# A decoder of twelve sublayers: the last step of its token-wise layer norms moved from VectorE to ScalarE, in pairs of tiles

## The chip, the core and the metric

The kernel runs on one core of one Trainium2 chip. The metric is the device time of one execution in microseconds (us), the median of several runs of the whole program. Every time below is of the whole decoder unless a stage is named.

## What is computed

The reference is a decoder of four layers with three sublayers each (a token mixer, a cross attention, a feed-forward or mixture of experts). All data are f32, the activations are 2 x 1024 tokens of 256 channels. After each of the twelve sublayers comes the same step, a residual add and a layer norm over the channels without gain or bias:

```python
def _layernorm(x, axis=-1, eps=1e-05):
    m = jnp.mean(x, axis=axis, keepdims=True)
    v = jnp.var(x, axis=axis, keepdims=True)
    return (x - m) / jnp.sqrt(v + eps)
...
    x = _layernorm(x + _L0_attn_ref(x, ...), axis=-1)
    x = _layernorm(x + _L0_xattn_ref(x, ctx_768, ...), axis=-1)
    x = _layernorm(x + _L0_ffn_ref(x, ...), axis=-1)
    ...
    x = _layernorm(x + _L3_ffn_ref(x, L3_ffn_W1, L3_ffn_b1, L3_ffn_W2, L3_ffn_b2), axis=-1)
    return x
```

The change touches only how these twelve norms are computed.

## The kernel before, in words

The 2048 tokens are 16 tiles of 128 (TT = 16), one token per partition. The residual stream is held twice: `xr` with tokens on the partitions (128 x 16 x 256) and `xT` with channels on the partitions. Sublayers run one after another, each in blocks that end with a barrier of all engines. Inside a block every engine runs its own list of instructions in order, and waits on semaphores that others raise; nothing is reordered.

`TokenNorm` (lines 223 to 275) is the common end of the twelve sublayers. For tile t: VectorE adds sublayer output and residual into z (`add`), takes `bn_stats` (L251) and `bn_aggr` (L247, mean and variance), adds eps (L254) and takes the reciprocal of the variance (L259); ScalarE takes the root (`root`, L263); VectorE computes (z - mean) * root into `xr` (`norm`, L239); TensorE transposes the tile in two halves (`turn`, L274); ScalarE copies the transposes to `xT` (`take`, L267). VectorE's loop is skewed by hand: its step t holds add(t), bn_aggr(t-1), bn_stats(t), eps(t-1), norm(t-2), reciprocal(t-1). z is a ring of 4 tiles. `turn(t)` on TensorE waits for norm(t) and for take(t-2), since two PSUM banks are used for the transposes.

Who calls it:
- `project_norm` (L304): L0x, L1a, L1x, L2a, L2x, L3a, L3x. TensorE makes product t (four MATMUL instructions of 256 columns with an output matrix, L326; two transposes in L2x, L324), then turn(t - AHEAD) with AHEAD 3; ScalarE does root(t), take(t-3). L0x, L1x, L2a and L3x also add an output bias to `xr` on VectorE (L335), two tiles ahead. In L1a (AHEAD 8) ScalarE first applies Silu to the product (`squash`, L358), four tiles at a time, whose function table must be loaded in place of the root's, and back.
- `mlp_norm` (L372): L0a_o (Gelu, three hidden tiles) and L3f (Relu, eight hidden tiles, the last sublayer, which stores `xr` with SyncE and needs no transposes). TensorE's step t holds some `up` products (L394) for the next group of four tiles, `down(t)` (L403), turn(t-3). ScalarE's step t holds the activations of those ups (`hide`, L423), root(t-1), take(t-4). For Gelu the three hides of a group all stand at the group's first step; for Relu two stand at each step. Down products of a group wait until all hides of the group are done.
- `collect_norm` (L1990): L0f and L2f, whose add gathers rows with DMAs that GpSimd issues.
- L1f_ln (L1526), where z is complete ahead of the norm, so there is no add.

Step t of ScalarE in `project_norm`, and the waits of `turn`:

```python
                    if t < TT:
                        tail.root(act, t)
                    if t >= BEHIND:
                        tail.take(act, t - BEHIND)
...
        pe.wait_ge(self.normed, t + 1)
        if t >= 2:
            pe.wait_ge(self.taken, t - 1)
```

Of the kernel before, what the change touches and what calls it, by code (L numbers as in the profile page):

```python
# [15 lines left out]
P = 128  # L16
# [205 lines left out]

class TokenNorm:


    def __init__(self, k, sb, sem, turns=None, z=None):
        self.k, self.turns = k, turns
        ring = sb("z", [P, 4, C]) if z is None else None
        self.z = (lambda t: ring[:, t % 4, :]) if z is None else z
        self.ringed = z is None  # L230
        self.stats, self.mean_var, self.line = sb("stats", [P, TT, 6]), sb("mean_var", [P, TT, 2]), sb("line", [P, TT, 2])
        self.added, self.counted, self.averaged, self.lifted, self.inverted, self.rooted, self.normed, self.turned, self.taken = (sem(n) for n in (
            "added", "counted", "averaged", "lifted", "inverted", "rooted", "normed", "turned", "taken"))

    def vector(self, dve, add, eps=1e-5):

        def norm(t):
            dve.wait_ge(self.rooted, t + 1)
            dve.tensor_scalar(self.k.xr[:, t, :], self.z(t), self.mean_var[:, t, 0:1], self.line[:, t, 1:2], ALU.subtract, ALU.mult).then_inc(self.normed, 1)  # L239
        for t in range(TT + 2):  # L240
            if t < TT and add is not None:
                if self.ringed and t >= 4:
                    dve.wait_ge(self.normed, t - 3)
                add(dve, t, self.z(t)).then_inc(self.added, 1)
            if 1 <= t <= TT:
                dve.wait_ge(self.counted, t)
                dve.bn_aggr(self.mean_var[:, t - 1, :], self.stats[:, t - 1, :]).then_inc(self.averaged, 1)  # L247
            if t < TT:
# [3 lines left out]
            if 1 <= t <= TT:  # L252
                dve.wait_ge(self.averaged, t)
                dve.tensor_scalar(self.line[:, t - 1, 0:1], self.mean_var[:, t - 1, 1:2], eps, None, ALU.add).then_inc(self.lifted, 1)  # L254
            if t >= 2:
                norm(t - 2)
            if 1 <= t <= TT:
                dve.wait_ge(self.lifted, t)
                dve.reciprocal(self.line[:, t - 1, 0:1], self.line[:, t - 1, 0:1]).then_inc(self.inverted, 1)  # L259

    def root(self, act, t):
        act.wait_ge(self.inverted, t + 1)
        act.activation(self.line[:, t, 1:2], self.line[:, t, 0:1], ACT.Sqrt).then_inc(self.rooted, 1)  # L263
# [2780 lines left out]
```

## Time and profile before

| | us |
|---|---|
| median of 3 runs (6753.08 to 6760.66) | 6754.23 |
| the profiled execution, its own time | 6757.58 |
| its span in the trace | 6755.8 |
| TensorE busy in the span | 4114.7 (61%) |
| VectorE busy | 3345.7 (50%) |
| ScalarE busy | 1252.7 (19%) |
| mean granted TensorE clock | 0.763 of full speed |

A row of the timeline names the start in us from the beginning of the span, the duration, the engine, the line of the kernel, the operation, what it writes and reads, and in brackets how long the engine had been idle and what released it. DVE is VectorE, ACT ScalarE, PE TensorE's matmuls and PEld its weight loads. Instructions that follow each other on one engine overlap a little, so a duration is longer than the distance of two starts.

### The profile page before, as it was taken

The numbers are of one execution on the slowest core, as the hardware profiler recorded it, in microseconds if no ns is written. First come the engines' busy times: TensorE is split into PE (matmuls) and PEld (weight loads), VectorE is DVE, ScalarE is ACT, GpSimd is POOL, SyncE is SP. The second block draws the span as 40 slices with busy tenths as digits, with TensorE's granted clock in tenths as the row PEclk, the third lists the DMA queues.
The fourth block names the chain that finished last, engine by engine and source line by source line (L and its number), as shares of the span: only waits on it lengthen the run. The fifth ranks groups of instructions, "written<-read, shape, count | busy, mean of one in ns | idle before, by whom it ended". The sixth has DMA issues, their size and how long they took to land. (4 is left out here: it accounts for less than half of the span.)

```text
span 6755.8 us, 68180 instructions
## 1 busy us (share of the span) xinstructions
PE 4114.7 (61%) x19210; PEld 2933.8 (43%) x19212; DVE 3345.7 (50%) x10647; ACT 1252.7 (19%) x3661; POOL 996.9 (15%) x828
## 2 busy tenths in 40 slices
PE   4531110011148849966987773697995759977897
PEld 1210000000026738844875661484453527844675
DVE  1249999999944521133655566552001144444443
ACT  1100000000023302222001444341110104412231
POOL 0012122122102220011330220130002202200000
PEclk7865555555577969977666895696897879988999
DMA  1021101111000034420000000000002300000000
GB/s 53 33 66 30 30 19 26 30 30 30 16 21 13 4 120 175 175 90 7 0 7 13 5 5 15 8 0 6 31 0 105 91 18 4 4 12 2 1 0 26
DMA packets 234545, 223.01 MB, mean 33 GB/s; under 512 B 178688, under 2 KB 212873, under 8 KB 229706
## 3 DMA queue, kind: packets, MB, share of 16 engines
q1 hardware_dynamic: 220106, 120.82, 6.5%
q0 software_dynamic: 14208, 99.63, 4.2%
q8 instruction: 81, 1.33, 0.1%
q14 instruction: 150, 1.23, 0.1%
HBM read 177.40 MB, written 42.99 MB: 33 GB/s over the span
## 5 line engine op out<-in xcount | busy, mean ns | idle before, releaser
L2830 PE MATMUL psum<-L0s_read,L0s_pick 128*32 128x512 f32 x256 | 147.7, 743 | 1337.9 <-POOL L0s_read L2808 1337.9
L2830 PEld LDWEIGHTS psum<-L0s_read,L0s_pick 128*32 128x32 f32 x256 | 32.5, 133 | 1453.1 <-issue 1453.1
L2862 DVE TENSOR_TENSOR L0s_t<-L0s_hist,L0s_jin 128x64 f32<-128x64 f32 x1024 | 317.0, 310 | 90.4 <-POOL L0s_add L2799 28.1
L2863 DVE TENSOR_TENSOR L0s_t<-L0s_hist,L0s_jin 128x64 f32<-128x64 f32 x1024 | 316.5, 309 | 0.0
L1940 PE MATMUL psum<-L0f_xc,L0f_w 128*128 128x256 f32 x1344 | 300.6, 382 | 8.3 <-DMA L0f_w<-in_L_ffn_experts,L0f_experts 8.3
L2869 DVE TENSOR_TENSOR L0s_t<-L0s_jin,L0s_ts 128x64 f32<-128x64 f32 x1024 | 299.2, 292 | 0.0
L2842 ACT ACTIVATE L0s_out<-psum 32x512 f32<-32x512 f32 x32 | 18.8, 586 | 1508.3 <-PE psum L2830 1508.3
L2799 POOL TENSOR_TENSOR L0s_add<-L0s_jin,L0s_kin 128x1024 f32<-128x1024 f32 x64 | 157.9, 2497 | 852.9 <-DMA L0s_kin<-L0a_rows_r 852.9
L1940 PEld LDWEIGHTS psum<-L0f_xc,L0f_w 128*128 128x128 f32 x1344 | 255.7, 192 | 42.6 <-issue 8.7
L2871 DVE TENSOR_TENSOR L0s_hist<-L0s_t 128x64 f32<-128x64 f32 x1024 | 256.6, 251 | 35.3
L2867 DVE TENSOR_TENSOR L0s_t<-L0s_t,L0s_add 128x64 f32<-128x64 f32 x1024 | 270.8, 264 | 0.0
L1982 DVE TENSOR_TENSOR L0f_inner_h<-psum,L0f_gated 128x256 f32<-128x256 f32 x168 | 71.4, 425 | 365.4 <-ACT L0f_gated L1960 365.3
L2519 PE MATMUL psum<-L1a_pick,L1a_qk 128*128 128x8 f32 x1088 | 206.3, 335 | 47.5 <-POOL L1a_qk L2498 47.5
L2808 POOL TENSOR_TENSOR L0s_read<-L0s_hist,L0s_kin 128x1024 f32<-128x1024 f32 x64 | 121.9, 1934 | 762.2 <-DVEq L2875 762.2
L2519 PEld LDWEIGHTS psum<-L1a_pick,L1a_qk 128*128 128x128 f32 x1088 | 205.0, 297 | 49.2 <-DMA L1a_spread<-in_c_spread 47.7
L2121 PE MATMUL psum<-L2r_h,L2r_w 128*128 128x512 f32 x512 | 220.8, 593 | 3.1 <-ACT L2r_h L2142 3.1
L2865 DVE TENSOR_REDUCE L0s_ts<-L0s_t 128x4 f32<-128x64 f32 x1024 | 217.5, 212 | 0.0
L2498 POOL TENSOR_TENSOR L1a_qk<-L1a_qs,L1a_ks 128x2176 f32<-128x2176 f32 x32 | 143.6, 4511 | 432.4 <-SPq L2488 274.5
L2538 PE MATMUL psum<-L1a_attnT,L1a_spread 128*128 128x128 f32 (+1 forms) x1088 | 169.1, 324 | 45.1 <-DVE L1a_pv L2611 23.5
L274 PE MATMUL psum<-ident,xr 128*128 128x128 f32 x352 | 91.3, 354 | 155.4 <-DVE xr L239 98.7
L2538 PEld LDWEIGHTS psum<-L1a_attnT,L1a_spread 128*128 128x128 f32 (+1 forms) x1088 | 159.2, 233 | 59.4 <-DVE L1a_pv L2611 26.6
L2149 DVE COPY L2f_logits<-psum 128x32 f32 x4 | 0.8, 191 | 353.9 <-PE psum L2129 353.9
(817 smaller groups left out, 9739.5 us busy)
## 6 DMA issues: line engine op xcount, KB each, us to landing
L2f_w<-in_L_ffn_eW POOLq DMA_DIRECT2D x16, 1024.0 KB, 8.7
L0s_jin<-L0a_rows_decay SPq DMA_DIRECT2D x64, 128.0 KB, 3.0
L0s_jin<-L0a_rows_akn SPq DMA_DIRECT2D x64, 128.0 KB, 3.2
L0s_jin<-L0a_rows_kn SPq DMA_DIRECT2D x64, 128.0 KB, 3.4
L0s_jin<-L0a_rows_v SPq DMA_DIRECT2D x64, 128.0 KB, 3.3
L0f_slot_rows<-L0f_slots_zero SPq DMA_DIRECT2D x6, 1024.0 KB, 8.7
L0f_x<-L0f_slot_rows SPq DMA_DIRECT2D x24, 256.0 KB, 9.4
L0f_out_rows<-L0f_y SPq DMA_DIRECT2D x24, 256.0 KB, 9.6
```

Of the source, the lines that this page charges most:

```text
L1940: mm = pe.matmul(k.ps[m % 4][:, ts(half, ST)], v[:, u, c, ts(m, P)], xc[:, u, c, :], start=c == 0, stop=c == CH - 1)
L2121: mm = pe.matmul(k.ps[m % 4], w2[:, c, ts(m, P)], h1[:, c, :], start=c == 0, stop=c == MH8 - 1)
L2519: mm = pe.matmul(s_banks[u][:, t, ts(c, HC)], qk[:, u, c, t, :], pick[:], start=True, stop=True)
L2538: mm = pe.matmul(k.ps[1 + n % 4][:, ts(t % 4, P)], spread[:rows, c, t % 8, :], attnT[:rows, t // 8, :], start=True, stop=True)
L2799: a = pool.tensor_tensor(add[:, u, :, c, :], jin[:, u, 3].rearrange("p j t -> p t j"), kin[:, u, 0, c, :].unsqueeze(2).broadcast_to([P, SC ...
L2830: mm = pe.matmul(k.ps[half][:BH, :], pick[:], read[:, ts(half, HALF), c, :], start=c == 0, stop=c == KD - 1)
L2862: dve.tensor_tensor(t_a[:], prev, row(1), ALU.mult).then_inc(step, 1)
L2863: dve.tensor_tensor(t_b[:], prev, row(0), ALU.mult).then_inc(step, 1)
L2865: dve.tensor_reduce(t_s[:], t_a[:], AX.X, ALU.add).then_inc(step, 1)
L2867: dve.tensor_tensor(t_c[:], t_b[:], add[:, u, t], ALU.add).then_inc(step, 1)
L2869: dve.tensor_tensor(t_d[:], row(2), t_s[:].unsqueeze(2).broadcast_to([P, KD, D]), ALU.mult).then_inc(step, 1)
L2871: last = dve.tensor_tensor(hist[:, u, t], t_c[:], t_d[:], ALU.subtract)
```

## The change

ScalarE computes the last step as Identity(z * inv + shift), with inv = 1/sqrt(var + eps) and shift = -mean * inv as operands per partition. ScalarE takes the root of two tiles in one instruction, with eps as its bias; VectorE then takes the reciprocal of two tiles in one instruction and the shift of two tiles in one instruction. The addition of eps and the old norm on VectorE are gone; a memset of eps is added in each norm. VectorE's step t now holds add(t), bn_aggr(t-1), for odd t from 3 the reciprocal of pair (t-3)/2, bn_stats(t), and for odd t the shift of the same pair. ScalarE's step t (`scalar`) holds root of the pair that ends with t for odd t, norm(t-2), take(t-4). The ring z has 8 tiles in place of 4; AHEAD is 4 in place of 3 (10 in place of 8 with Silu). In `mlp_norm` the root of a tile stood one step after the tile; now it stands at the step of the pair's second tile, behind that step's hides.

```diff
--- before.py
+++ after.py
@@ -220,47 +220,72 @@
     normalise(k, name, units, C, eps=eps, square_scale=1.0 / C, centre=centre, gain=gain, bias=bias)
 
 
+RING, TAIL = 8, 4
+
+
 class TokenNorm:
 
 
     def __init__(self, k, sb, sem, turns=None, z=None):
         self.k, self.turns = k, turns
-        ring = sb("z", [P, 4, C]) if z is None else None
-        self.z = (lambda t: ring[:, t % 4, :]) if z is None else z
+        ring = sb("z", [P, RING, C]) if z is None else None
+        self.z = (lambda t: ring[:, t % RING, :]) if z is None else z
         self.ringed = z is None
-        self.stats, self.mean_var, self.line = sb("stats", [P, TT, 6]), sb("mean_var", [P, TT, 2]), sb("line", [P, TT, 2])
-        self.added, self.counted, self.averaged, self.lifted, self.inverted, self.rooted, self.normed, self.turned, self.taken = (sem(n) for n in (
-            "added", "counted", "averaged", "lifted", "inverted", "rooted", "normed", "turned", "taken"))
+        self.stats, self.mean_var = sb("stats", [P, TT, 6]), sb("mean_var", [P, TT, 2])
+        self.root_col, self.inv, self.shift, self.eps = sb("root", [P, TT]), sb("inv", [P, TT]), sb("shift", [P, TT]), sb("eps", [P, 1])
+        self.eps_set, self.added, self.counted, self.averaged, self.rooted, self.inverted, self.shifted, self.normed, self.turned, self.taken = (sem(n) for n in (
+            "eps_set", "added", "counted", "averaged", "rooted", "inverted", "shifted", "normed", "turned", "taken"))
 
     def vector(self, dve, add, eps=1e-5):
 
-        def norm(t):
-            dve.wait_ge(self.rooted, t + 1)
-            dve.tensor_scalar(self.k.xr[:, t, :], self.z(t), self.mean_var[:, t, 0:1], self.line[:, t, 1:2], ALU.subtract, ALU.mult).then_inc(self.normed, 1)
-        for t in range(TT + 2):
+
+        dve.memset(self.eps[:], eps).then_inc(self.eps_set, 1)
+
+        def invert(g):
+            dve.wait_ge(self.rooted, g + 1)
+            dve.reciprocal(self.inv[:, ts(g, 2)], self.root_col[:, ts(g, 2)]).then_inc(self.inverted, 1)
+
+        def shift(g):
+            dve.wait_ge(self.inverted, g + 1)
+            dve.scalar_tensor_tensor(self.shift[:, ts(g, 2)], self.mean_var[:, ts(g, 2), 0], -1.0, self.inv[:, ts(g, 2)], ALU.mult, ALU.mult).then_inc(self.shifted, 1)
+        for t in range(TT + 4):
             if t < TT and add is not None:
-                if self.ringed and t >= 4:
-                    dve.wait_ge(self.normed, t - 3)
+                if self.ringed and t >= RING:
+                    dve.wait_ge(self.normed, t - RING + 1)
                 add(dve, t, self.z(t)).then_inc(self.added, 1)
             if 1 <= t <= TT:
                 dve.wait_ge(self.counted, t)
                 dve.bn_aggr(self.mean_var[:, t - 1, :], self.stats[:, t - 1, :]).then_inc(self.averaged, 1)
+            if t >= 3 and t % 2 == 1 and t // 2 - 1 < TT // 2:
+                invert(t // 2 - 1)
             if t < TT:
                 if add is not None:
                     dve.wait_ge(self.added, t + 1)
                 dve.bn_stats(self.stats[:, t, :], self.z(t)).then_inc(self.counted, 1)
-            if 1 <= t <= TT:
-                dve.wait_ge(self.averaged, t)
-                dve.tensor_scalar(self.line[:, t - 1, 0:1], self.mean_var[:, t - 1, 1:2], eps, None, ALU.add).then_inc(self.lifted, 1)
-            if t >= 2:
-                norm(t - 2)
-            if 1 <= t <= TT:
-                dve.wait_ge(self.lifted, t)
-                dve.reciprocal(self.line[:, t - 1, 0:1], self.line[:, t - 1, 0:1]).then_inc(self.inverted, 1)
+            if t >= 3 and t % 2 == 1 and t // 2 - 1 < TT // 2:
+                shift(t // 2 - 1)
 
     def root(self, act, t):
-        act.wait_ge(self.inverted, t + 1)
-        act.activation(self.line[:, t, 1:2], self.line[:, t, 0:1], ACT.Sqrt).then_inc(self.rooted, 1)
+
+
+        if t % 2 == 1 and t < TT:
+            if t == 1:
+                act.wait_ge(self.eps_set, 1)
+            act.wait_ge(self.averaged, t + 1)
+            act.activation(self.root_col[:, t - 1:t + 1], self.mean_var[:, t - 1:t + 1, 1], ACT.Sqrt, bias=self.eps[:, 0:1]).then_inc(self.rooted, 1)
+
+    def norm(self, act, t):
+        act.wait_ge(self.shifted, t // 2 + 1)
+        act.activation(self.k.xr[:, t, :], self.z(t), ACT.Identity, bias=self.shift[:, t:t + 1], scale=self.inv[:, t:t + 1]).then_inc(self.normed, 1)
+
+    def scalar(self, act, t, take=True):
+
+
+        self.root(act, t)
+        if 2 <= t < TT + 2:
+            self.norm(act, t - 2)
+        if t >= TAIL and take:
+            self.take(act, t - TAIL)
 
     def take(self, act, t):
         act.wait_ge(self.turned, t + 1)
@@ -305,7 +330,7 @@
 
 
     nc = k.nc
-    AHEAD, BEHIND = 3 if act_fn is None else 8, 3
+    AHEAD = 4 if act_fn is None else 10
     with k.sublayer(name) as (sb, sem):
         tail = TokenNorm(k, sb, sem, [k.ps[n][:, :C] for n in (6, 7)])
         banks = [k.ps[n][:, :C] for n in (2, 3, 4, 5)]
@@ -359,14 +384,11 @@
                 if act_fn is not None:
                     for t in range(4):
                         squash(t)
-                for t in range(TT + BEHIND):
+                for t in range(TT + TAIL):
                     if act_fn is not None and t % 4 == 0:
                         for t2 in range(t + 4, min(t + 8, TT)):
                             squash(t2)
-                    if t < TT:
-                        tail.root(act, t)
-                    if t >= BEHIND:
-                        tail.take(act, t - BEHIND)
+                    tail.scalar(act, t)
 
 
 def mlp_norm(k, name, src, w1, hidden, b1, act_fn, w2, bias, last=None):
@@ -375,7 +397,7 @@
     nc = k.nc
     MH = len(hidden)
     NB = 4
-    AHEAD = 3
+    AHEAD = 4
     TPC = TC // P
     turn_of = [[m for m in range(MH) if m * TPC // MH == j] for j in range(TPC)] if act_fn == ACT.Relu else [range(MH), (), (), ()]
     with k.sublayer(name) as (sb, sem):
@@ -423,14 +445,11 @@
                     act.activation(h[:hidden[m], i % 2, m, :], k.ps[n % NB][:hidden[m], :], act_fn, bias=b1(m)).then_inc(h_ready, 1)
                 for m in range(MH):
                     hide(0, m)
-                for t in range(TT + AHEAD + 1):
+                for t in range(TT + TAIL):
                     if t < TT and t // TPC + 1 < NTC:
                         for m in turn_of[t % TPC]:
                             hide(t // TPC + 1, m)
-                    if 1 <= t <= TT:
-                        tail.root(act, t - 1)
-                    if t > AHEAD and last is None:
-                        tail.take(act, t - AHEAD - 1)
+                    tail.scalar(act, t, take=last is None)
 
             @block.vector
             def _(dve):
@@ -1531,11 +1550,8 @@
 
                 @block.scalar
                 def _(act):
-                    for t in range(TT + 2):
-                        if t < TT:
-                            tail.root(act, t)
-                        if t >= 2:
-                            tail.take(act, t - 2)
+                    for t in range(TT + TAIL):
+                        tail.scalar(act, t)
 
                 @block.tensor
                 def _(pe):
@@ -2019,11 +2035,8 @@
             def _(act):
                 if scale != 1.0:
                     act.activation(k.xr[:], k.xr[:], ACT.Copy, scale=scale).then_inc(scaled, 1)
-                for t in range(TT + 2):
-                    if t < TT:
-                        tail.root(act, t)
-                    if t >= 2:
-                        tail.take(act, t - 2)
+                for t in range(TT + TAIL):
+                    tail.scalar(act, t)
 
             @block.tensor
             def _(pe):
```

## Rows read from the trace of the kernel before

**Rows 1.** the page's busy times of each engine over the span.
```profile
PE 4114.7 (61%) x19210; PEld 2933.8 (43%) x19212; DVE 3345.7 (50%) x10647; ACT 1252.7 (19%) x3661; POOL 996.9 (15%) x828
```

**Rows 2.** the timeline of L0x's norm, one tile in the steady part.
```profile
2345.09 0.42 DVE L345 TENSOR_TENSOR L0x_o_z<-psum,xr 128x256 f32<-128x256 f32 x1
2345.43 0.17 DVE L247 BATCH_NORM_AGGREGATE L0x_o_mean_var<-L0x_o_stats 128x2 f32<-128x6 f32 x1
...
2345.55 0.43 DVE L251 BATCH_NORM_STATS2 L0x_o_stats<-L0x_o_z 128x6 f32<-128x256 f32 x1
...
2346.26 0.16 DVE L259 RECIPROCAL L0x_o_line<-L0x_o_line 128x1 f32<-128x1 f32 x1
2346.34 0.41 DVE L335 TENSOR_TENSOR xr<-xr,L0x_out_out_b 128x256 f32<-128x256 f32 x1
2346.45 0.20 ACT L263 ACTIVATE L0x_o_line<-L0x_o_line 128x1 f32<-128x1 f32 x1 [1.10 <-DVE L0x_o_line L259]
2346.56 0.35 ACT L267 COPY xT<-psum 128x256 f32<-128x256 f32 x1
...
2347.03 0.20 PEld L274 LDWEIGHTS psum<-ident,xr 128*128 128x128 f32 x2 [0.66 <-DVE xr L239]
...
2348.45 0.42 DVE L345 TENSOR_TENSOR L0x_o_z<-psum,xr 128x256 f32<-128x256 f32 x1
```

**Rows 3.** adds of L0x, L3a by line (min/median/max ns, first to last start).
```profile
L345 DVE TENSOR_TENSOR L0x_o_z<-psum,xr x16: 416/424/425, 2334.5 to 2358.5; 128x256 f32<-128x256 f32 x16
L345 DVE TENSOR_TENSOR L3a_o_z<-psum,xr x16: 403/419/426, 5937.3 to 5959.9; 128x256 f32<-128x256 f32 x16
```

**Rows 4.** the timeline, the last copies to xT of L0x and of L3a.
```profile
2361.97 0.80 ACT L267 COPY xT<-psum 128x256 f32<-128x256 f32 x2 [0.57 <-PE psum L274]
...
5963.08 0.65 ACT L267 COPY xT<-psum 128x256 f32<-128x256 f32 x2 [0.32 <-PE psum L274]
```

**Rows 5.** ScalarE's groups by line and shape (busy us, mean ns, idle).
```profile
L214 ACT ACTIVATE L3x_lnT<-L3x_lnT,L3x_cols 128x512 f32<-128x512 f32 x8 | 6.0, 804 | 7.2 <-DVE L3x_lnT L193 7.1
...
L204 ACT ACTIVATE L0f_rms_sq<-xT 128x512 f32<-128x512 f32 x4 | 2.2, 618 | 4.8 <-PEq L70 4.8
...
L1435 ACT ACTIVATE L1f_junk<-xr 128x256 f32 x14 | 5.6, 399 | 0.0
...
L1437 ACT ACTIVATE L1f_st<-L1f_st,L1f_eps 128x1 f32<-128x1 f32 x32 | 9.4, 294 | 0.7
```

**Rows 6.** VectorE by line and shape, a small one with an operand per partition.
```profile
L1477 DVE TENSOR_SCALAR L1f_st<-L1f_st,L1f_g 128x1 f32<-128x1 f32 x32 | 6.8, 213 | 1.1
```

**Rows 7.** timeline of L0a_o: table load, adds of tiles 4 and 8, last copies.
```profile
1987.54 1.28 ACT L423 ACT_TABLE_LOAD   x1
...
1992.70 0.42 DVE L445 TENSOR_TENSOR L0a_o_mlp_z<-psum,xr 128x256 f32<-128x256 f32 x1 [5.09 <-PE psum L403]
...
2005.42 0.42 DVE L445 TENSOR_TENSOR L0a_o_mlp_z<-psum,xr 128x256 f32<-128x256 f32 x1 [5.71 <-PE psum L403]
...
2021.67 0.65 ACT L267 COPY xT<-psum 128x256 f32<-128x256 f32 x2 [0.32 <-PE psum L274]
```

**Rows 8.** timeline of L3f: the add of tile 11, the last norm.
```profile
6736.58 0.42 DVE L445 TENSOR_TENSOR L3f_mlp_z<-psum,xr 128x256 f32<-128x256 f32 x1 [5.23 <-PE psum L403]
...
6752.78 0.41 DVE L239 TENSOR_SCALAR xr<-L3f_mlp_z,L3f_mlp_mean_var,L3f_mlp_line 128x256 f32<-128x256 f32 x1 [0.27 <-ACT L3f_mlp_line L263]
```

**Rows 9.** timeline of L1a: a table load for Silu, the last copies.
```profile
3662.89 1.28 ACT L358 ACT_TABLE_LOAD   x1
...
3677.46 0.83 ACT L267 COPY xT<-psum 128x256 f32<-128x256 f32 x2 [0.39 <-PE psum L274]
```

**Rows 10.** copies to xT of L1f_ln by line (first to last start).
```profile
L267 ACT COPY xT<-psum x16: 352/353/372, 4279.4 to 4291.5; 128x256 f32<-128x256 f32 x16
```

**Rows 11.** the timeline of L0f's norm: the last gather's add, the last copy.
```profile
2989.99 0.48 DVE L2009 SCALAR_TENSOR_TENSOR L0f_collect_first<-L0f_collect_y,L0f_shares,xr 128x256 f32<-128x256 f32 x1 [0.74 <-DMA L0f_collect_y<-L0f_out_rows,L0f_slots]
...
2995.29 0.37 ACT L267 COPY xT<-psum 128x256 f32<-128x256 f32 x1 [0.38 <-PE psum L274]
```


## The prediction

> **What bounds the kernel now.** I read the page first, for the shares: TensorE is busy 61% of the span, VectorE 50%, ScalarE 19% [rows 1]. That invites the thought that work moved from VectorE to the idle ScalarE is gained. But the norms are twelve short stages with limits of their own, so the next view is the timeline of one of them.
>
> In L0x [rows 2], from one odd tile's add at 2345.09 the chain runs: VectorE's five more instructions up to the reciprocal's end at 2346.42, root on ScalarE 0.03 later, copy to `xT` from 2346.56 to 2346.91, TensorE's turn 0.12 later at 2347.03, behind it the next product, and its add at 2348.45. This is the loop: turn(t-3) waits for a copy that stands behind a root that stands behind VectorE's whole step, and the product after the turn waits with it. 3.36 us bring two tiles forward. 15 tiles take 24.0 us from first to last add [rows 3]; the loop alone would give 25.2, less what four products made ahead save at the start. So neither engine's busy time but this round of three engines sets the pace, and VectorE's sum matters only as far as it lies on the round. The last add is followed by 4.2 us of tail, up to the last copy's end at 2362.77 [rows 3, 4]. Since each sublayer ends in a barrier, tails count in full, twelve times.
>
> **The change part by part.** Prices. The new norm on ScalarE has two operands per partition. The same form with 512 columns takes 0.804 us; 256 columns less are worth 0.618 - 0.399 = 0.219, so it takes 0.59 [rows 5], against 0.41 on VectorE [rows 8]. Behind it the next instruction starts 0.50 later (0.09 overlap, as root to copy [rows 2]). Root with eps as operand: 0.294 [rows 5], against 0.20 [rows 2]; next start 0.20 later. Reciprocal of two columns: as of one, 0.156; the next starts 0.08 later. The shift isn't in the trace; it lies between that 0.156 and 0.213, a small instruction with an operand per partition [rows 6]; I take 0.20, nearer to the second because it has two sources. Memset: at most such a small instruction, 0.06 to 0.2, once a stage, mostly before the first product lands.
>
> Busy times: VectorE loses 192 x (0.41 + 0.14 + 0.16) = 136 us (0.14 for the addition of eps) and gets 96 x 0.36 = 35 back; ScalarE goes up by 192 x (0.59 - 0.20) + 96 x 0.294 = 103. Neither is the sum below.
>
> The new round, from an odd tile's add at 0: bn_aggr at 0.34, reciprocal 0.46, bn_stats 0.54, shift 0.88 to 1.08. Norm of an even tile starts at 1.11 on ScalarE. Turn waits for it and for take(t-2), which stands right behind it in the same step: copy 1.61 to 1.96. Turn at 2.08, next product's add 1.42 later (2347.03 to 2348.45): 3.50. The round was 3.36. What left VectorE (two small instructions and 0.32 of norm) came back as the norm on ScalarE, longer, and in series with the copy. AHEAD 4 in place of 3 buys nothing, since norm and shift stand one pair later. Odd tiles have 3.14 and wait behind. VectorE's own sum per pair, with bias adds of 0.33, is 2.41, so its relief is idle time.
>
> *L0x, L1x, L2a, L3x, L2x.* Steps 0 to 2 cost 1.13 each, so add 3 comes at 3.4; its norm needs no copy yet, so add 5 at 3.4 + 1.11 + 0.59 + 0.12 + 1.42 = 6.6; five rounds later add 15 at 24.1, where it was 24.0: 0.1. Tail: norm(12) at 1.11, take(10) 1.61, root(15) 1.87, norm(13) 2.07, take(11) 2.57; reciprocal and shift wait for root(15), norm(14) 2.83, take(12) 3.33, norm(15) 3.59, take(13) 4.09 to 4.44, turn(15) 4.56, take(15) 5.06 to 5.42. It was 4.23, so +1.2, with the memset +1.4 a stage, 7.0 in all. L2x has a cheaper turn and product, before and after.
>
> *L3a.* No bias add; before, adds reached the 15th 22.6 us after the first, and the end 3.8 later (5963.73) [rows 3, 4]. Now: products give add 3 at 2.7, add 5 at 5.9, add 15 at 23.4, tail 5.4: 28.8 against 26.5, +2.4.
>
> *L0a_o.* A new wait: ScalarE's step 3 holds root of tiles 2 and 3, which waits for bn_aggr(3) in VectorE's step 4, behind add(4), and product 4 is made only after the next group's ups. Behind that root stand norm(1), the Gelu table load (1.28) and three hides (2.2), then norm(2) and take(0), for which turn(2) waits. Before, root(2) was ready at once and load and hides lay beside the ups, from 1987.54 on, with add(4) at 1992.70 [rows 7]. Now: add(4) 1992.25, root 1992.8, load 1993.6, hides to 1997.1, take(0) to 1997.9, turn(2) 1998.05, where TensorE was ready at 1995.25: 2.8 lost, and 0.75 more at turn(3), behind the load back. Old stalls of this group, about 0.5 twice, go. So add(8) comes at 2007.3, not 2005.42; a group takes 15.05 for 12.72. Twice that is 4.7, less the 0.45 won at add(4), plus 0.3 for the longer round in the last group, plus 1.2 of tail: +5.8 behind the old end at 2022.32.
> The Trainium skill, in "ScalarE: Activation LUTs" (What ACT_TABLE_LOAD costs), puts a switch of tables at 2.66 us, load and drain. By that, four loads that now lie on TensorE's path would add 4 x 1.38 = 5.5 and the total would be 6780. The sum goes by the row, a load of 1.28 with the next instruction right behind.
>
> *L3f.* The hides of step 11 now stand behind norm(8), whose shift comes in VectorE's step 11, after add 11 at 6736.58 [rows 8]. Hides from 6736.58 + 1.11 + 0.50 = 6738.2 to 6739.5; down(12), for which no ups are left as cover, waits for them: it began 0.1 before that add, now 3.1 after. In the earlier groups the next two ups stand between and cover this. Tail: norm(15) ends 3.46 after the last add for 2.77. +3.9.
>
> *L1f_ln.* ScalarE becomes the bound: root 0.20, two norms, two copies (0.27 each) a pair, 1.74, or 0.87 a tile; it was 12.1 us for 15 tiles, 0.81 [rows 10]. First copy 1.0 later, the rest 0.3: +1.3.
>
> *L0f, L2f.* Gathers set the pace. Only the tail from the last gather's add counts, 2989.99 to 2995.66 [rows 11], 5.7; by the list above 6.9: +1.2 each, 2.5.
>
> *L1a.* ScalarE was idle in VectorE's and loads' shadow; six loads stay. The squashes of the last group were held by TensorE's turns and come earlier with AHEAD 10: the load at 3662.89 [rows 9] I place at 3661.2, the end at 3675.6 for 3678.3: -2.7. This is the least certain term, 3 us to either side.
>
> **Sum:** 7.0 + 2.4 + 5.8 + 3.9 + 1.3 + 2.5 - 2.7 = +20.2. The profiled execution (6757.6, span 6755.8) would go to 6777.8; it stands 3.4 above the median of the runs, so against that I say 6774.
>
> **Rivals.** What a measurement of this kernel can tell from no change is about 0.2%, 13.5 us.
> *Faster: TensorE is not held.* If norm and copy on ScalarE end before TensorE gets to the turn, a pair costs TensorE's own 2 x 1.3 = 2.6 in place of 3.36 (1.42 less the hand-over). Six stages then win 5 x 0.76 and 0.6 at the start and lose 1.2 at the end, 3.2 each, 19; with the hides covered too, what is left of the other terms is 3. Total 6738. For it: VectorE is full in most of these stages now. Against it: it decides only where the chain from add to turn falls from 2.08 to under 1.2, and norm and copy alone are 0.85. Chance 0.12.
> *No change: terms one side smaller.* If the hides of the two `mlp_norm` stages are covered by something I missed (7.9 less), or norm, shift and hand-overs come out 0.3 a round shorter (30 rounds, 9 less), the result is 6765 to 6767. Chance 0.20.
> *Table loads.* Were Identity not in the table that the root has loaded, each pair would need two loads: 96 x 2 x 1.28 = 246 us, 7000. Against it: L214 is Identity behind a root and its group has no load beside it [rows 5]. The Trainium skill, same page (Table sets), has identity in every set; by that rule, the trace agrees. Chance 0.02.
> *My case*, rounds no shorter and hides late: 0.66.
>
> **Numbers.** Forecast 6774. The price bounds are 30 rounds x 0.1 = 3, L1a 3, the hides 4, the runs' own 3; together some 9 about it, with the case of no change below. The range reaches to 6757 at the low end, into that case, and to 6795 above, for late hides worth half more and rounds of 3.8. Faster 0.12, same 0.20, slower 0.68.
>
> **What would show it.** Right: in L0x odd adds 3.5 us apart with TensorE idle before L274 for the copy; VectorE's busy time near 3245 and ScalarE's near 1355; about 5.4 from last add to last copy; in L0a_o the second Gelu load after add(4), not before; in L3f down(12) three us late. Wrong: adds under 3.2 apart, or loads at Identity's line, or hides beside the ups as before; any of these takes its term out.

## The result and the profile after

The kernel after ran in **6766.83 us** (median of 17 runs, 6761.38 to 6777.27), the kernel before beside it in 6756.15 (17 runs, 6745.25 to 6764.16). The ratio is 1.0018, 95% interval 1.0011 to 1.0026: 12 us slower, 7 to 18. A second set of the same kernel (e0) gave 1.0022 (1.0013 to 1.0031). The forecast was 6774, from a profiled execution of 6757.58; the profiled execution after took 6765.53, span 6763.7.

The page after, busy times over the span:

```profile
PE 4106.9 (61%) x19212; PEld 2936.3 (43%) x19212; DVE 3272.5 (48%) x10275; ACT 1337.5 (20%) x3757; POOL 997.6 (15%) x828
```

Against [rows 1] VectorE is relieved of 73 us, ScalarE carries 85 more, and the kernel is slower. The stages show why. The next fence is the timeline of L0x's norm after, one round in the steady part; it answers to [rows 2].

```profile
2347.98 0.42 DVE L370 TENSOR_TENSOR L0x_o_z<-psum,xr 128x256 f32<-128x256 f32 x1 [1.74 <-PE psum L351]
...
2348.32 0.17 DVE L258 BATCH_NORM_AGGREGATE L0x_o_mean_var<-L0x_o_stats 128x2 f32<-128x6 f32 x1
2348.41 0.13 DVE L246 RECIPROCAL L0x_o_inv<-L0x_o_root 128x2 f32<-128x2 f32 x1
2348.46 0.41 DVE L264 BATCH_NORM_STATS2 L0x_o_stats<-L0x_o_z 128x6 f32<-128x256 f32 x1
2348.79 0.14 DVE L250 SCALAR_TENSOR_TENSOR L0x_o_shift<-L0x_o_mean_var,L0x_o_inv 128x2 f32<-128x2 f32 x1
...
2348.97 0.60 ACT L279 ACTIVATE xr<-L0x_o_z,L0x_o_shift,L0x_o_inv 128x256 f32<-128x256 f32 x1 [2.59 <-DVE L0x_o_shift L250]
2349.47 0.35 ACT L292 COPY xT<-psum 128x256 f32<-128x256 f32 x1
...
2349.93 0.20 PEld L299 LDWEIGHTS psum<-ident,xr 128*128 128x128 f32 x2 [0.81 <-ACT xr L279]
2349.97 0.41 PE L299 MATMUL psum<-ident,xr 128*128 128x128 f32 x2 [0.43 <-ACT xT L292]
...
2351.35 0.42 DVE L370 TENSOR_TENSOR L0x_o_z<-psum,xr 128x256 f32<-128x256 f32 x1 [0.50 <-PE psum L351]
```

Read it from add to add: norm starts 0.99 after the add, the copy 0.50 after the norm, the turn 0.46 after the copy, the next odd add 1.42 after the turn. That is 3.37 for two tiles, where it was 3.36. The copy ends at 2349.82 and the turn's matmul names it as what it waited for. All four legs are the ones forecast; only the first is 0.12 shorter: the shift takes 0.14 and not 0.20, and it starts 0.81 after the add and not 0.88.

The start of the same stage (timeline of L0x after, from the first add on):

```profile
2339.78 0.42 DVE L370 TENSOR_TENSOR L0x_o_z<-psum,xr 128x256 f32<-128x256 f32 x1
...
2342.36 0.17 DVE L258 BATCH_NORM_AGGREGATE L0x_o_mean_var<-L0x_o_stats 128x2 f32<-128x6 f32 x1
...
2342.62 1.28 ACT L275 ACT_TABLE_LOAD   x1 [11.23 <-DVE L0x_o_mean_var L258]
...
2343.91 0.30 ACT L275 ACTIVATE L0x_o_root<-L0x_o_mean_var,L0x_o_eps 128x2 f32<-128x2 f32 x1
...
2345.48 0.69 PE L299 MATMUL psum<-ident,xr 128*128 128x128 f32 x2 [2.36 <-ACT xr L279]
```

This I had not foreseen. The table load for Sqrt waits for bn_aggr of tile 1 and puts the first root 1.3 us behind it; TensorE then stands for 2.36 us ahead of its first turn. Add 5 comes 8.20 after add 0, where the forecast had 6.6.

The tail of L0x after, from the last add's start to the last copy's end (against [rows 3, 4]): 2364.85 to 2370.31 is 5.46, where it was 4.23. In L1x, L2a, L3a and L3x it is 5.3 to 5.5, but there it was 3.8 before.

```profile
2364.85 0.42 DVE L370 TENSOR_TENSOR L0x_o_z<-psum,xr 128x256 f32<-128x256 f32 x1 [1.40 <-PE psum L351]
...
2369.94 0.37 ACT L292 COPY xT<-psum 128x256 f32<-128x256 f32 x1 [0.50 <-PE psum L299]
```

L0a_o after, timeline behind add(4), which came at 1990.31 (it answers to [rows 7]):

```profile
1990.86 0.29 ACT L275 ACTIVATE L0a_o_mlp_root<-L0a_o_mlp_mean_var,L0a_o_mlp_eps 128x2 f32<-128x2 f32 x1 [4.88 <-DVE L0a_o_mlp_mean_var L258]
...
1991.66 1.28 ACT L445 ACT_TABLE_LOAD   x1
...
1992.95 1.84 ACT L445 ACTIVATE L0a_o_mlp_h<-psum,L0a_o_cols 128x512 f32<-128x512 f32 x3
...
1995.17 0.38 ACT L292 COPY xT<-psum 128x256 f32<-128x256 f32 x1
...
1995.69 0.41 PE L299 MATMUL psum<-ident,xr 128*128 128x128 f32 x2 [2.26 <-ACT xT L292]
```

ScalarE idles 4.88 us until bn_aggr(3), then does root, norm, load and three hides while TensorE waits 2.26 us for the copy behind them. Before, load and hides lay beside the ups.

L3f after, timeline behind the add of tile 11 [rows 8]:

```profile
6740.76 0.42 DVE L464 TENSOR_TENSOR L3f_mlp_z<-psum,xr 128x256 f32<-128x256 f32 x1 [5.67 <-PE psum L425]
...
6741.74 0.60 ACT L279 ACTIVATE xr<-L3f_mlp_z,L3f_mlp_shift,L3f_mlp_inv 128x256 f32<-128x256 f32 x1 [5.38 <-DVE L3f_mlp_shift L250]
6742.25 1.25 ACT L445 ACTIVATE L3f_mlp_h<-psum,L3f_b 128x512 f32<-128x512 f32 x2
...
6743.64 4.55 PE L425 MATMUL psum<-L3f_w,L3f_mlp_h 128*128 128x256 f32 x20 [2.99 <-ACT L3f_mlp_h L445]
```

The hides of step 11 stand behind norm(8), and down(12) begins 2.9 after the add, TensorE idle for 2.99.

All twelve stages, each from its first bn_stats to its last copy's start (L3f, which has no copies, to its last bn_stats), in us, from the two profiles. The forecast's terms stand beside them; its 0.7 for L3f's tail is left out, since the stage ends ahead of it here:

```
              L0a_o  L0x  L0f  L1a  L1x  L1f  L2a  L2x  L2f  L3a  L3x  L3f   sum
before         39.7 27.4 39.7 34.0 27.0 15.2 27.4 25.3 42.2 25.7 27.3 89.6  420.5
after          46.1 29.7 41.0 30.1 29.0 16.3 29.5 26.7 43.2 27.9 29.7 92.8  442.0
difference     +6.4 +2.3 +1.3 -3.9 +2.0 +1.1 +2.1 +1.4 +1.0 +2.2 +2.4 +3.2  +21.5
forecast       +5.8 +1.4 +1.2 -2.7 +1.4 +1.3 +1.4 +1.4 +1.2 +2.4 +1.4 +3.2  +19.4
```

The stages are 21.5 us longer, the time only some 12. The stretches between them, whose instructions are the same, took 6335.3 of the span before and 6321.7 after. That is taken up under e0 and e10.

### The profile page after: what moved, and what is told of

It reads as the page before. It is cut to its first block and busy times, and to the rows that moved or that the text cites. A ratio compares the mean times of both kernels' runs of the same rounds, so it can differ in the third digit from the quotient of the medians.

```text
span 6763.7 us, 67902 instructions
## 1 busy us (share of the span) xinstructions
PE 4106.9 (61%) x19212; PEld 2936.3 (43%) x19212; DVE 3272.5 (48%) x10275; ACT 1337.5 (20%) x3757; POOL 997.6 (15%) x828
```

## Experiments

"Stages" is the sum as in the table above, "rest" the span less it. The ratio is to the kernel before on the same chip, with its 95% interval; 0.1% is 6.8 us.

```
                          median   ratio  interval          stages  rest
e0  after again           6772.0  1.0022  1.0013 to 1.0031   441.9  6321
e1  take ahead of norm    6762.3  1.0013  1.0004 to 1.0022   429.9  6326
e2  hides one step ahead  6759.5  1.0012  1.0003 to 1.0021   431.3  6329
e4  norm twice            6833.7  1.0119  1.0103 to 1.0134   499.0  6339
e5  before, AHEAD 4       6764.2  1.0008  0.9999 to 1.0017   430.6  6333
e6  norm on VectorE       6729.4  0.9961  0.9948 to 0.9975   395.4  6334
e7  after, AHEAD 5        6764.5  1.0007  0.9998 to 1.0016   429.1  6333
e9  e6 and e2             6724.2  0.9952  0.9938 to 0.9965   392.7  6330
e10 before again          6756.0  1.0000  0.9990 to 1.0010   420.7  6332
e11 before, take first    6735.4  0.9970  0.9958 to 0.9982   403.2  6325
e12 after, one wait       6768.8  1.0019  1.0010 to 1.0028   435.6  6330
e13 e9 and e12            6712.3  0.9935  0.9921 to 0.9948   384.5  6326
```

**e4, the price doubled.**

```
+ act.activation(self.dummy[:, t, :], self.z(t), ACT.Identity, bias=..., scale=...)
  act.activation(self.k.xr[:, t, :], self.z(t), ACT.Identity, bias=..., scale=...)
```

> The kernel after, with every norm on ScalarE issued twice (the first result goes into a buffer that nobody reads), so that its price of 0.60 us, 0.50 up to the next start, is doubled. My theory (norm and copy lie in series on the round): of each two tiles the norm that the turn waits for costs 0.5 more and the second one partly, so a round goes from about 3.4 to 3.9 or 4.2; 5 to 7 rounds in each of 7 stages give 18 to 40 us, tails of 4 to 5 norms another 2 us in each of 12 stages, 20 to 24: 6805 to 6830. The rival (TensorE's own sum sets the pace, ScalarE has 0.5 us a tile to spare): only the tails, 20 to 24 us, 6787 to 6791.

Odd adds of L0x went from 3.37 to 3.86 apart: one norm's 0.49 a round, so of the two extra norms of a pair only one counts. The stages grew by 57 us against the kernel after; the time by some 68, above the 6830 I gave. L1a and L1f_ln, which I had not counted, grew by 8 each, and the rest was 17 longer, of which the edit explains 2, L3f's tail. The rival falls: ScalarE's norm is on the path.

**e1, the order in ScalarE's step.**

```
+ if t >= TAIL and take: self.take(act, t - TAIL)
  if 2 <= t < TT + 2: self.norm(act, t - 2)
- if t >= TAIL and take: self.take(act, t - TAIL)
```

> The kernel after, with one step of ScalarE turned round: take(t-4) ahead of norm(t-2). My theory (the round add, shift, norm, copy, turn, product sets the pace, and the norm counts because the copy stands behind it): the copy is ready at once, so it moves into ScalarE's wait for the shift, and the round loses the part of the copy behind the norm less what the copy puts ahead of it, about 0.26 us of 3.4; over some 5 rounds in each of 7 stages 8 to 9 us, and 0.3 us less of tail in each of 12, so about 10 us less than the kernel after, 6757, close to the kernel before. The rival (the pace is set by TensorE's own sum of turn and product, 1.4 us a tile, and the change costs only tails): 0 to 3 us less, 6764 to 6767.

Rounds fell from 3.37 to 3.05 and the stages by 12.1. The time fell by less than that (1.0013 against 1.0018 and 1.0022), with intervals that overlap.

**e2, hides one step ahead.** In `mlp_norm`, `tail.scalar(act, t - 1, ...)` in place of `tail.scalar(act, t, ...)`.

> The kernel after, with the hides of a step in mlp_norm issued one step ahead of the root, norm and copy they now stand behind. My theory (in L0a_o the Gelu table load and three hides wait behind the root of tiles 2 and 3, in L3f the hides of step 11 behind norm(8)): L0a_o about 4.5 us shorter, L3f about 3.2, in all 8 less than the kernel after, 6759. The rival (these stages are longer only through their longer tail and round): 0 to 1 us less.

The Gelu load of L0a_o lay beside the ups again:

```profile
1985.79 1.28 ACT L445 ACT_TABLE_LOAD   x1
1987.09 1.27 ACT L445 ACTIVATE L0a_o_mlp_h<-psum,L0a_o_cols 128x512 f32<-128x512 f32 x2
```

L0a_o fell by 5.9 to 40.2, L3f by 3.2 to 89.6, its length before. The stages lost 10.7. Both late hides are shown. The time is only 7 us (medians) below the kernel after's, with intervals that overlap.

**e5, more distance for the kernel before.** `AHEAD, BEHIND = 4, 4` in place of 3, 3.

> The kernel before with one edit: in project_norm the turn stands four products behind and not three, and ScalarE's take with it (3 to 4 in both places). My theory of the kernel before (a round add, shift-less norm step, copy, turn, product of 3.36 us for two tiles, no engine full): with one more tile of distance TensorE no longer waits for it, VectorE's own sum of a tile, some 1.5 to 1.6 us with the bias, is the next bound, 3.0 to 3.2 for two tiles, so 1 to 2 us less in each of the five stages with a bias or a turn, some 8 us less in all, 6745. The rival (VectorE's sum is the bound already): no change, or 1 us more by the longer tail.

Both were wrong: the stages grew by 10 (the time by 5, an interval that reaches no change). Past the start the adds of L0x are still 3.36 for two tiles (11.53, 14.89, 18.25, 21.61, 24.99 after the first). The growth lies in the start and the tail: in L0x TensorE stands for 2.85 us in one piece ahead of the third turn, its granted clock in the 4.34 us from add 5 to add 7 is 0.74, where it was 1.00 in the kernel before, and the tail is 0.3 longer. My expectation was careless: with the take moved too, it stands behind the root of its step as before: product t still waits, through its turn, for the copy that follows root(t-2), so the distance changes nothing in the loop.

**e11, the loop itself.** The kernel before with take(t-3) issued ahead of root(t).

> The kernel before with one edit: in project_norm ScalarE issues take(t-3) ahead of root(t) in a step. e5 had the same rounds of 3.36 us as before once it ran, since its takes had moved back with the turns and each still stood behind the root of its step. My theory (that order closes the round): with the copy ahead of the root it is broken; the stages with a bias fall to VectorE's own sum of 3.14 for two tiles, 1 us less in each of four, L3a and L2x, without a bias, to TensorE's 2.6 to 2.8, 3 us less each: 8 to 10 us less in the stages. The rival (another loop closes, through the banks of the turns or of the products): rounds stay at 3.36.

The adds by line (min/median/max ns, first to last start), which answer to [rows 3]:

```profile
L345 DVE TENSOR_TENSOR L0x_o_z<-psum,xr x16: 403/418/426, 2332.1 to 2354.6; 128x256 f32<-128x256 f32 x16
...
L345 DVE TENSOR_TENSOR L3a_o_z<-psum,xr x16: 405/417/425, 5914.1 to 5933.6; 128x256 f32<-128x256 f32 x16
```

22.5 us in L0x for 24.0, in steady steps of 3.13 for two tiles; 19.5 in L3a for 22.6, in steps of 2.72. The steps and the ratio of 0.9970, for two lines changed places, settle what bounded the kernel before: the copy behind the root closed the round. In the kernel before, the turn's matmul right behind the copy of [rows 2] names that copy as what it waited for:

```profile
2347.06 0.41 PE L274 MATMUL psum<-ident,xr 128*128 128x128 f32 x2 [0.29 <-ACT xT L267]
```

The next bound in a stage with a bias, VectorE's own 1.57 a tile, lies only 7% below it; in e11 VectorE has no idle time left in the steady part of L0x. The stages lost 17.3, more than the 8 to 10 expected: the four with a bias won 1.7 to 2.1 each and not 1, and L1a won 2.2.

**e6, one part alone.** Paired root and reciprocal, but the last step of the norm on VectorE:

```
-    def shift(g): ...
+    def norm(t):
+        dve.wait_ge(self.inverted, t // 2 + 1)
+        dve.tensor_scalar(self.k.xr[:, t, :], self.z(t), self.mean_var[:, t, 0:1], self.inv[:, t:t + 1], ALU.subtract, ALU.mult)...
...
-            self.norm(act, t - 2)
```

> One part of the change alone: root and reciprocal for two tiles in one instruction as in the kernel after, with the same waits and AHEAD, but the last step of the norm stays on VectorE (three steps behind), and there is no shift. My theory (what the change loses is the norm of 0.60 on ScalarE in series with the copy and the longer tail): per round the 0.5 on ScalarE goes and 0.4 on VectorE comes at another place, behind bn_stats; VectorE then carries about 1.5 us a tile in the stages with a bias and becomes the bound there, so rounds of 3.0 to 3.2 and tails 0.5 to 1 shorter than after: 8 to 15 us less than the kernel after, 6752 to 6759. The rival (the pairing itself is what costs, since the first tile of each pair waits for the second): no less than the kernel after, 6764 to 6772.

This is the run that matters most. 0.9961: by the ratios 26 us below before and some 38 below after (23 and 37 by the medians), over twice what I expected. The stages say 25 and 47. The timeline of L0x in e6:

```profile
2346.88 0.42 DVE L365 TENSOR_TENSOR L0x_o_z<-psum,xr 128x256 f32<-128x256 f32 x1
...
2347.21 0.17 DVE L258 BATCH_NORM_AGGREGATE L0x_o_mean_var<-L0x_o_stats 128x2 f32<-128x6 f32 x1
2347.30 0.13 DVE L246 RECIPROCAL L0x_o_inv<-L0x_o_root 128x2 f32<-128x2 f32 x1
2347.35 0.40 DVE L264 BATCH_NORM_STATS2 L0x_o_stats<-L0x_o_z 128x6 f32<-128x256 f32 x1
2347.67 0.40 DVE L250 TENSOR_SCALAR xr<-L0x_o_z,L0x_o_mean_var,L0x_o_inv 128x256 f32<-128x256 f32 x1
2347.98 0.41 DVE L355 TENSOR_TENSOR xr<-xr,L0x_out_out_b 128x256 f32<-128x256 f32 x1
...
2348.32 0.41 DVE L365 TENSOR_TENSOR L0x_o_z<-psum,xr 128x256 f32<-128x256 f32 x1
```

VectorE never waits: 1.44 a tile, 2.88 for two. As I read it, the root now needs bn_aggr alone, not reciprocal and the instructions ahead of it, so the copy behind it comes early and the loop is gone, and eps and half of the reciprocals are off the engine that sets the pace. L0a_o and L3f are back at 39.7 and 89.6. So what e6 keeps of the change wins some 26 us, and what it leaves out, norm and shift for ScalarE, costs some 38. What e6 keeps is more than the pairs: the root ahead of the reciprocal, eps as the root's operand, the ring of 8 and AHEAD 4. No run takes these apart; which of them wins is argued, not shown.

**e7, AHEAD 5 and take five behind in the kernel after.**

> The kernel after with one edit: in project_norm the turn stands five products behind and not four, ScalarE's take too. My theory (in the kernel after TensorE is held by the copy that stands behind norm(t-2)): with another tile of distance the copy of turn(t-2) is asked for one step later, TensorE's own 1.4 us a tile is the bound, 2.8 in place of 3.4 for two tiles, so 2 to 3.5 us less in each of six stages, less 0.5 each for the longer tail: 10 to 18 us less than the kernel after, 6749 to 6757. The rival (the loop closes through the ring of products' banks, not through the copy): no less than after, 6766.

The stages lost 12.9 us and the time 7 to 10 (intervals overlap), near the expectation, but for another reason: the odd adds of L0x are still 3.36 apart in the end (12.05, 15.41, 18.78, 22.17 after the first). The gain is one more product ahead at the start, which covers the late table load (e12 below): add 7 comes at 8.69 in place of 11.57, and the tail takes 0.5 back. The theory as put fell, and with it the thought that distance opens this loop.

**e12, one wait ahead of the first root.** The wait for `eps_set` is left out (VectorE's memset stands ahead of the bn_aggr that is waited for).

> The kernel after without ScalarE's wait for eps_set: the first root waits for bn_aggr of tile 1 alone, which stands behind the memset on VectorE. In the kernel after the Sqrt table load of a stage starts only when bn_aggr(1) is done and the root stands 1.34 us behind it; in the kernel before it was issued as the stage began, 2 us ahead of the first add. My theory (the second wait in front of the first root is what put the load behind it, and the load lies on the path to the first norm): load early again, the first norm 1.3 us earlier and so the whole stage in L0x, L1x, L2a, L2x, L3a and L3x, 6 to 8 us less in the stages, 434 to 436, and about as much in the time, 6759 to 6761. The rival (the load is late whatever the waits, or it is hidden): no difference, 442.

```profile
2336.98 1.28 ACT L273 ACT_TABLE_LOAD   x1 [7.13 <-PEq L70]
2341.02 0.30 ACT L273 ACTIVATE L0x_o_root<-L0x_o_mean_var,L0x_o_eps 128x2 f32<-128x2 f32 x1 [2.76 <-DVE L0x_o_mean_var L258]
```

The load begins as the stage does, add 5 of L0x comes 6.41 after add 0 and not 8.20, and the six stages lost 8.1 us together (from 1.0 in L3a to 1.8 in L0x). So the late load is shown.

Not all of what was lost at the start is the load itself. In L1x add 5 comes 7.63 after add 0 in the first profile of the kernel after, 7.11 in the second (e0) and 6.41 in e12. The windows of its start and next round (length, busy times of PE, PEld, DVE, ACT, POOL, TensorE's granted clock, DMA share, GB/s), two of the first profile and one of the second:

```profile
4028.70:4033.00 4.30, 1.96 (x8) 1.57 (x9) 2.55 (x12) 2.44 (x5) 0.00 (x0) 0.85 0.00 0
4033.00:4036.40 3.40, 3.29 (x12) 2.00 (x10) 2.46 (x11) 1.61 (x5) 0.00 (x0) 0.69 0.00 0
```

```profile
4023.80:4027.50 3.70, 1.43 (x9) 1.27 (x10) 2.47 (x12) 2.38 (x5) 0.00 (x0) 1.00 0.00 0
```

With the clock at 1.00, its upper level of 2.4 GHz, the late load costs 0.7 here, and 1.0 in L3a, also at 1.00. In L0x, L2a and L3x the same window of the kernel after has 0.71 to 0.77, so part of it ran at the lower level, and there add 5 came 1.7 to 1.8 later than in e12. In e12 these windows have 1.00.

The time didn't follow: 1.0019. Against the kernel after 1.7 came back in L3f and 9 in the rest. The 1.7 is not this edit's: e1 has the same 94.5 in L3f, whose code is the kernel after's there. Against the kernel before e12's time (+13) agrees with its stages (+15); it is the kernel after that ran faster than its stages say.

**e9 and e13, versions to keep.** e9 is e6 with e2's order; e13 adds e12's single wait.

> The kernel e6 (paired root and reciprocal, last step of the norm still on VectorE) with the hides of mlp_norm issued one step ahead of the root. e6 had the two mlp_norm stages at 39.7 and 89.6, as before. If the root of two tiles, which waits for the second one, is what held hides and Gelu load in L0a_o, it wins 1 to 2 us there and nothing in L3f, 6728 against e6's 6729 to 6730 (which the times cannot tell, the profile's stage can). If nothing is held there once the norm is off ScalarE, both stages stay as they are.

> The version for which the runs so far speak: root and reciprocal of two tiles in one instruction, last step of the norm on VectorE, hides of mlp_norm one step ahead (that is e9, 392.7 us in the stages and 0.9952 of the kernel before), and one wait in front of the first root as in e12. If the late table load costs e9 too, 6 to 8 us less in the stages, 385 to 387, and 6716 to 6720, a ratio of about 0.994. If VectorE, full at 1.44 us a tile, makes up for the late start anyway, 392 and 0.995.

e9 won 4.1 us in L0a_o (39.7 to 35.6), where I had 1 to 2. Adds 4 to 8 and 8 to 12 take 12.72 and 7.69 in the kernel before, 13.24 and 8.45 in e6, 11.34 and 6.25 in e9. So about 1.3 us of it undoes a hold that e6 has and the kernel before has not; the other 2.8 or so are a gain over the kernel before, whose cause was not traced. e13 took 8.2 off the stages and ran in 6712.3, **0.9935** (0.9921 to 0.9948): 44 us faster than before, 56 faster than after.

**e0 and e10, both kernels again.**

> The kernel after, unchanged, for a second profile. The first one had 21.5 us more than before in the norm stages (first bn_stats to last copy, twelve stages), and 13.6 less in the stretches between them, whose code is the same. If that is TensorE's granted clock by chance, the stretches between come back to some 6330 (they were 6335 before, 6326 to 6339 in four other kernels) at the same 442 in the stages; if it is a lasting effect of the change, they stay near 6322. Time about 6766.

> The kernel before, unchanged, for a second profile. Its first had 420.5 us in the twelve norm stages and 6335 between them; the two profiles of the kernel after had 6321 and 6322 between them, seven other kernels 6326 to 6339. If TensorE's granted clock moves this sum by chance, this run falls anywhere from 6320 to 6340 with 420 in the stages; if the kernel after has something of its own there, it falls near 6335 again.

The sums of the stages repeat to 0.2 us (single stages to 0.6). The rest doesn't: 6325 to 6339 in the twelve other profiles, 6321 and 6322 in the two of the kernel after. Part of it is plainly chance. The stretch between L3a and L3x, whole engines by window, in the first and in the second profile of the kernel before (columns as above):

```profile
5963.40:6585.70 622.30, 516.67 (x2736) 357.69 (x2737) 253.58 (x389) 148.84 (x244) 22.51 (x32) 0.91 0.02 4
```

```profile
5967.30:6582.90 615.60, 509.98 (x2736) 355.44 (x2737) 253.52 (x389) 148.79 (x244) 22.49 (x32) 0.93 0.02 4
```

Same kernel, same 2736 matmuls, 6.7 us apart, with TensorE's granted clock at 0.91 and 0.93. The kernel after had 615.7 here. But by the ratios of 17 and 11 runs the kernel after lies 9 and 7 us below what its stages say, at the edge of the intervals or past them. The other eleven variants lie from 2 above to 8 below. Whether the slower stages give something back to the clock behind them, or this is the draw, no run here tells; it stays open.

## Why the prediction was right, and where it missed

**What bounds it: right.** The round of three engines was read correctly; e11 breaks it by order alone, e4 lengthens it by one norm's 0.49, e5 shows that distance doesn't touch it. The sentence that AHEAD 4 buys nothing held for the round (e5, e7); at the start of a stage one more product ahead did buy something (e7). That VectorE's relief would be idle time held as well. What the reading left out is how near VectorE was as the next bound (3.13 against 3.36): its relief was worth nothing here, but would be worth something once the copy came free (e11 and e6 both run at VectorE's own pace, 3.13 and 2.88).

**The round: mis-sized.** Forecast 3.50, measured 3.37. Half of that is the shift, put at 0.20 and measured at 0.14; the other half is the instructions ahead of it, which follow each other a little faster than was read from [rows 2] (the shift starts at 0.81 and not 0.88). Over five rounds 0.65 us a stage.

**The start: missed.** The forecast had add 5 at 6.6 in L0x and found no cost in the start. A cost of the start was put at nothing: the table load, late by a second wait, cost 1.0 to 1.8 us in each of six stages (e12), the more where the granted clock fell behind the stall. With it gone, add 5 of L0x comes at 6.41, near the forecast. The two errors pull against each other: the shorter round alone would leave 0.75 of the +1.4 a stage, e12 has +0.4 to +0.9 in L0x, L1x, L2a, L2x and L3x, and the kernel after +2.0 to +2.4, in L2x +1.4. That L2x, and L3a with its +2.2 for +2.4, came out as forecast is therefore luck: two misses cancelled.

**Tails: right in L0x, short elsewhere.** 5.42 forecast, 5.46 measured in L0x. But the tail before was taken from L0x (4.23) for the others too, L3a apart; in L1x, L2a, L3x and L0a_o it was 3.8, so there it grew by 1.4 to 1.7 and not by 1.2.

**L0a_o: right in kind, 0.6 short.** Load and hides behind add(4) and root, a group of 14.70 us (1990.31 to 2005.01) for 15.05 forecast and 12.72 before. "Twice that" was not so: the second group, 7.69 before, grew by 3.0 and the first by 2.0, for 2.3 each. The tail grew by 1.7 for 1.2. Against the Trainium skill's "ScalarE: Activation LUTs" (What ACT_TABLE_LOAD costs) the trace decides: its 2.66 for a switch would have made this term 11.3, and the load took 1.28 with the hides 0.01 behind it.

**L3f: right.** down(12) begins 2.9 after the add for 3.1; e2 gives it back whole. Its tail grew by 0.5 (norm(15) ends 3.29 after the last add) for 0.7.

**L1a: right in sign,** -3.9 for -2.7; the kernel before alone moves by 0.6 here between two profiles. **L1f_ln, L0f, L2f:** within 0.3. In L1f_ln the term's own prices (0.87 for 0.81 over 15 tiles) would give 0.9 behind the first copy, where 0.3 was written and 0.1 came.

**Busy times: both off.** 3245 was forecast for VectorE and 3272.5 came, 1355 for ScalarE and 1337.5 came. On VectorE I took whole durations away; a small instruction that overlaps the next one occupies only the 0.05 to 0.08 up to the next start. With 192 x (0.32 + 0.05 + 0.07) gone and 96 x 0.11 back it is -74, as measured.

**The sum.** +20.2 forecast; +21.5 in the stages and 0.5 in L3f's tail came, but only +12 in the time. So the forecast of 6774 is 7 us high, inside its range. The case "slower by over 0.2%" met a ratio of 1.0018 whose interval lies on both sides of that bound, and 6766.8 is the time that the rival "no change" gave, 6765 to 6767. Neither of that rival's reasons held: the hides were late (e2), and a round came out 0.13 shorter than forecast, not 0.3. That the stages' sum lies within 2 us of the forecast is in part the cancelling of misses told above. What separates 6774 from 6767 is no term of the sum but its premise that the rest of the program stands still; why the rest was shorter stays open.

## What to carry to other kernels

Find the loop before moving work: here it ran add, root, copy, turn, product, and what counted was which instruction stood ahead of the copy in ScalarE's queue. An idle engine is no free place for work if the result, or something queued behind it, is on that loop; changing two lines' order (e11) won 20 us, and moving 0.4 us of work a tile to the idle engine cost some 38 against e6. Issue what waits for nothing ahead of what waits, and look where a table load lands when an instruction gets a second wait.

## What the hardware showed that I had not expected

Where a table load lands depended here on the number of waits ahead of its ACTIVATE. With one wait it began ahead of the wait (2336.98 in e12, 2.8 us idle behind it), with two it began only when one of them was over (2342.62 in the kernel after). There the trace shows the wait for bn_aggr, the one written last (L274), as an instruction of its own at 2342.57, just ahead of the load; the root itself carries the wait for `eps_set`. The kernel before has both forms at one line, the root of two other norms, the first without eps and so without a wait for it, the second with both:

```profile
215.44 1.28 ACT L209 ACT_TABLE_LOAD   x1
222.83 0.60 ACT L209 ACTIVATE L0a_kn_root<-psum 128x512 f32<-128x512 f32 x1 [6.10 <-PE psum L150]
...
1939.65 1.28 ACT L209 ACT_TABLE_LOAD   x1 [4.45 <-PE psum L150]
1940.94 0.69 ACT L209 ACTIVATE L0a_oln_root<-psum,L0a_oln_eps 128x512 f32<-128x512 f32 x1
```

Whether writing the two waits in the other order would free the load was not run.

A stall can cost more than itself. In e12's L3f, with the same 3 us pause ahead of down(12), the granted clock fell behind it (windows of L3f, columns as above):

```profile
6740.00:6744.00 4.00, 1.13 (x6) 0.65 (x4) 1.28 (x6) 1.75 (x3) 0.00 (x0) 1.00 0.08 26
6744.00:6749.60 5.60, 5.49 (x18) 4.58 (x19) 0.00 (x0) 0.00 (x0) 0.00 (x0) 0.70 0.01 5
```

With 0.70 behind the pause the stretch from add 11 to add 12 took 8.4 us; in the kernel after, with the same pause and the clock at 1.00, 6.7. Nothing in the code of these steps differs. e1 has the same 8.4 (granted clock 0.71), e0 and e7 the same 6.7. So the same pause is followed by a lower clock in some executions and not in others, and a profile of one execution can be 1.7 us off in one such place.
